# Cross-attention, second phase: one joined row-sum accumulator, and a normalisation in four pieces

## The diff under test

VectorE adds the second accumulator of a group to its first, behind the second tile of the next group (`join_sums`), and TensorE adds up only the first over the keys. The reciprocal and the multiplication are made in four pieces of 128 queries, behind tiles 8 to 11. The high part follows tile 13 instead of 10, the low part tile 16 instead of 12. Counts of `l_done` and `on_done` go by four a group.

```diff
--- before.py
+++ after.py
@@ -413,7 +413,7 @@
         columns_zero, columns_done, rows_full, rows_done, pick_done, ones_done = (
             sem(n) for n in ("columns_zero", "columns_done", "rows_full", "rows_done", "pick_done", "ones_done"))
         sc_full, p_done, pv_done = sem("sc_full"), sem("p_done"), sem("pv_done")
-        sum_dve = sem("sum_dve")
+        sum_dve, joined = sem("sum_dve"), sem("sums_joined")
         l_full, l_done, on_done, on_hi, on_lo = (sem(n) for n in ("l_full", "l_done", "on_done", "on_hi", "on_lo"))
         wo_in = [sem(f"wo_in{b}") for b in range(2)]
         wo_hi, wo_lo, po_out = sem("wo_hi"), sem("wo_lo"), sem("po_out")
@@ -487,19 +487,25 @@
                 dve.tensor_tensor(pick[:, g, :], t.ident[:, g:g + 1].broadcast_to([P, P]),
                                   t.ident[:, DH + g:DH + g + 1].broadcast_to([P, P]), ALU.add).then_inc(pick_done, 1)
 
-            def normalise(g):
+            def normalise(g, qt):
+                c = slice(qt * P, (qt + 1) * P)
                 dve.wait_ge(l_full, g + 1)
-                dve.reciprocal(l_inv[:], pl[:]).then_inc(l_done, 1)
-                dve.wait_ge(l_done, g + 1)
+                dve.reciprocal(l_inv[:, c], pl[:, c]).then_inc(l_done, 1)
+                dve.wait_ge(l_done, g * TT + qt + 1)
                 dve.wait_ge(po_out, g + 1)
-                if g:
+                if g and qt == 0:
                     dve.wait_ge(on_lo, g)
-                dve.tensor_tensor(on[:], po_raw[:], l_inv[:], ALU.mult).then_inc(on_done, 1)
+                dve.tensor_tensor(on[:, c], po_raw[:, c], l_inv[:, c], ALU.mult).then_inc(on_done, 1)
+
+            def join_sums(g):
+
+                dve.wait_ge(sum_dve, (g + 1) * PER)
+                dve.tensor_tensor(sums[:, g % 2, 0], sums[:, g % 2, 0], sums[:, g % 2, 1], ALU.add).then_inc(joined, 1)
 
             def take_outputs(g):
                 dve.wait_ge(pv_done, (g + 1) * PER)
                 if g:
-                    dve.wait_ge(on_done, g)
+                    dve.wait_ge(on_done, g * TT)
                 dve.tensor_copy(po_raw[:], po[:]).then_inc(po_out, 1)
 
             def outputs_lo(g):
@@ -518,11 +524,13 @@
                 else:
                     dve.wait_ge(sum_dve, i - 1)
                     dve.tensor_tensor(s, s, probs[:, i % PS], ALU.add).then_inc(sum_dve, 1)
+                if g and n == 1:
+                    join_sums(g - 1)
                 if g and n == KT - 1:
                     take_outputs(g - 1)
-                if g and n == 8:
-                    normalise(g - 1)
-                if g and n == 12:
+                if g and 8 <= n < 8 + TT:
+                    normalise(g - 1, n - 8)
+                if g and n == 16:
                     outputs_lo(g - 1)
                 while step < steps_before(i + 1):
                     c, k = divmod(step, Quantizer.STEPS)
@@ -532,14 +540,16 @@
                         dve.wait_ge(quant.step, step)
                     quant.instruction(dve, k, w_chunk[:, c % 2])
                     step += 1
+            join_sums(G - 1)
             take_outputs(G - 1)
-            normalise(G - 1)
+            for qt in range(TT):
+                normalise(G - 1, qt)
             outputs_lo(G - 1)
 
         @block.scalar
         def _(act):
             def outputs_hi(g):
-                act.wait_ge(on_done, g + 1)
+                act.wait_ge(on_done, (g + 1) * TT)
                 act.activation(t.onT[:, 0, g, :], on[:], ACT.Copy).then_inc(on_hi, 1)
 
             act.wait_ge(rows_full, 1)
@@ -551,7 +561,7 @@
                     act.wait_ge(pv_done, i - PS + 1)
                     act.wait_ge(sum_dve, i - PS + 1)
                 act.activation(probs[:, i % PS], sc[:, i % SS], ACT.Exp, scale=SCALE).then_inc(p_done, 1)
-                if g and n == 10:
+                if g and n == 13:
                     outputs_hi(g - 1)
             outputs_hi(G - 1)
 
@@ -597,11 +607,10 @@
                     pe.wait_ge(ones_done, 1)
                     pe.wait_ge(rows_done, 1)
                 else:
-                    pe.wait_ge(l_done, g)
-                pe.wait_ge(sum_dve, (g + 1) * PER)
-                for s in range(SUMS):
-                    for h in range(2):
-                        mm = pe.matmul(pl[heads_of(h), :], ones[:], sums[:, g % 2, s, h, :], start=(s == 0), stop=(s == SUMS - 1))
+                    pe.wait_ge(l_done, g * TT)
+                pe.wait_ge(joined, g + 1)
+                for h in range(2):
+                    mm = pe.matmul(pl[heads_of(h), :], ones[:], sums[:, g % 2, 0, h, :], start=True, stop=True)
                 mm.then_inc(l_full, 1)
 
             pe.wait_ge(rows_done, 1)
```

## What the kernel has to compute

```python
x = x + cross_attention(layernorm(x), ctx)      # 512 queries, 8192 keys, 16 heads of 64
    sim  = einsum('bhid,bhjd->bhij', q, k) * scale
    attn = softmax(sim, axis=-1)
    out  = einsum('bhij,bhjd->bhid', attn, v)   # then @ Wo + bo
x = x + ttt_linear_block(layernorm(x))
x = x + fp4_ffn(layernorm(x))
```

## Baseline

| | |
|---|---|
| time, median of 3 | 2378.53 us (2378.07 to 2380.27) |
| time of the profiled execution | 2385.21 us |
| its span | 2383.5 us |
| mean granted TensorE clock | 0.977 |
| busy over the span: TensorE matmuls, VectorE, ScalarE, GpSimd | 94%, 76%, 39%, 18% |
| idle before ScalarE's exponentials (L553), for the scores | 453.0 us in 512 |
| idle before VectorE's additions (L520), for the exponentials | 174.7 us in 496 |
| busy from 1030 to 1100 us (70 us): TensorE, VectorE, ScalarE | 70.00, 55.52, 35.44 us |

### Profiler output for the unedited kernel

One profiled execution on the slowest core, in us unless ns is written; L12 is line 12 of the kernel. 1 busy time (PEld: TensorE's weight loads), 2 busy tenths in 40 slices (PEclk: granted clock), 3 DMA queues, 4 the chain that ended last, 5 costly groups with the idle time before them and its releaser, 6 DMA issues. The chain is left out here.

```text
span 2383.5 us, 38349 instructions
## 1 busy us (share of the span) xinstructions
PE 2250.3 (94%) x15560; PEld 1591.0 (67%) x15560; DVE 1813.3 (76%) x2353; ACT 918.1 (39%) x1305; POOL 429.4 (18%) x410
## 2 busy tenths in 40 slices
PE   4999999999998999999999999999989999979887
PEld 3887777877785555555555555555567889868676
DVE  4788888888888978787878787878756667661676
ACT  3222332323323545455554545554423323423321
POOL 1455463553642200000000000000030000024100
PEclk9999999999998999999999999999999999989898
DMA  6355555555555434434433334333220000060100
GB/s 159 128 184 201 170 196 177 184 201 172 193 179 183 147 116 125 125 121 124 121 121 123 125 117 125 117 124 123 81 70 19 1 1 1 1 223 29 49 1 18
DMA packets 152848, 278.57 MB, mean 117 GB/s; under 512 B 16224, under 2 KB 28512, under 8 KB 152672
## 3 DMA queue, kind: packets, MB, share of 16 engines
q1 hardware_dynamic: 152672, 276.11, 36.4%
HBM read 165.69 MB, written 110.36 MB: 116 GB/s over the span
## 5 line engine op out<-in xcount | busy, mean ns | idle before, releaser
L520 DVE TENSOR_TENSOR sums<-sums,probs 128x1024 f32<-128x1024 f32 x496 | 607.4, 1225 | 175.0 <-ACT probs L553 174.7
L323 DVE TENSOR_REDUCE maxima<-sc 128x2 f32<-128x1024 f32 x512 | 599.2, 1226 | 94.3 <-PE sc L362 94.0
L553 ACT ACTIVATE probs<-sc 128x1024 f32<-128x1024 f32 x512 | 488.4, 1028 | 453.0 <-PE sc L579 453.0
L376 PE MATMUL work_k<-ctxT,wkv 64*128 64x512 f32 x2304 | 618.8, 393 | 32.0 <-POOL ctxT L299 32.0
L378 PE MATMUL work_v<-wkv,ctxT 64*128 64x512 f32 x2304 | 619.0, 393 | 0.0
L376 PEld LDWEIGHTS work_k<-ctxT,wkv 64*128 64x128 f32 x2304 | 427.7, 186 | 120.6 <-POOL ctxT L299 38.4
L591 PE MATMUL po<-probs,v 128*64 128x512 f32 x2048 | 467.5, 598 | 0.0
L378 PEld LDWEIGHTS work_v<-wkv,ctxT 64*128 64x128 f32 x2304 | 427.6, 186 | 4.8
L576 PE MATMUL sc<-q,k_hi 64*128 64x512 f32 x2048 | 420.0, 407 | 0.7 <-ACT max_rows L546 0.7
L591 PEld LDWEIGHTS po<-probs,v 128*64 128x64 f32 x2048 | 135.7, 136 | 267.1 <-issue 196.5
L576 PEld LDWEIGHTS sc<-q,k_hi 64*128 64x128 f32 x2048 | 192.5, 186 | 145.1 <-issue 102.2
(11 more groups left out here) (234 smaller groups left out, 2355.8 us busy)
## 6 DMA issues: line engine op xcount, KB each, us to landing
keys_hi<-k_hi SPq DMA_DIRECT2D x128, 256.0 KB, 2.0
keys_lo<-k_lo SPq DMA_DIRECT2D x128, 256.0 KB, 2.4
values<-v_out SPq DMA_DIRECT2D x32, 1024.0 KB, 4.8
k_hi<-keys_hi SPq DMA_DIRECT2D x128, 256.0 KB, 2.7
k_lo<-keys_lo SPq DMA_DIRECT2D x128, 256.0 KB, 3.0
v<-values SPq DMA_DIRECT2D x128, 256.0 KB, 2.7
ctx_raw<-in_ctx SPq DMA_DIRECT2D x32, 768.0 KB, 9.6
w_raw<-in_L_attn_w SPq DMA_DIRECT2D x8, 1024.0 KB, 13.7
```

What stands on the lines that cost most here:

```text
L323: dve.tensor_reduce(t.maxima[:, j, qt, :, g], sc[:, m % 2], AX.X, ALU.max).then_inc(sc_free, 1)
L376: k = pe.matmul(work_k[:, pair % 2, :], t.wkv[upper, a, c, g * P:(g + 1) * P], ctxT[upper, j % 2, b, c, :], start=first, stop=last)
L520: dve.tensor_tensor(s, s, probs[:, i % PS], ALU.add).then_inc(sum_dve, 1)
L553: act.activation(probs[:, i % PS], sc[:, i % SS], ACT.Exp, scale=SCALE).then_inc(p_done, 1)
```

## A guess before measuring

TensorE was taken to set the second phase's pace: 8 x 0.86 = 6.9 us saved, 0.8 us given back by the pieces at the end, 6.1 us net; 2378.5 - 6.1 = 2372.4 us, range 2370.0 to 2376.5.

## Timing with the edit

The edit hardly moved the run time (-0.21%).

| | before | after |
|---|---|---|
| median of 22 runs each | 2379.4 us | 2375.07 us |
| lowest to highest | 2374.72 to 2386.48 us | 2369.36 to 2380.48 us |
| ratio, 95% interval | | 0.9979 (0.9970 to 0.9988) |
| span of the profiled execution | 2383.5 us | 2375.9 us |

What follows compares the result with a forecast made beforehand.

Steps and rivals of the forecast that it cites:

- Its sum: Whole kernel: 6.9 us saved on TensorE, 0.8 us given back at the end, 6.1 us net, 0.26% less.
- TensorE sets the pace, and the halved additions save 8 x 0.86 us: Second phase: row sums over two accumulators cost TensorE 1.72 us, eight times; one accumulator saves 0.86 us each, 6.9 us.
- The join is free inside the phase: VectorE's 1.23 us addition delays the outputs' copy to about 1003.1; TensorE wants it near 1005.7, so no wait follows.
- A piece of the reciprocal takes 0.95 us: VectorE's reciprocal: about 6.3 ns a column plus 0.14 us fixed, so 128 columns about 0.95 us, four 3.8 us.
- The pieces give back 0.8 us at the end: Behind the last group TensorE idles for the normalised output; four pieces need 4.8 to 5.0 us against 4.1 us.
- The last join is ready just in time: End of the second phase: the last join on VectorE ends just before TensorE asks for it.
- The strongest way to the other side: Pieces of 2.4 instead of 1.2 us use up ScalarE's slack; TensorE stalls about 3.3 us in seven groups, about 2395 us.

## Review

### Why the prediction was right

The main cause of the measured 5.0 us (2.9 to 7.1 us): TensorE, without a gap in the second phase, is spared one of two additions over the keys in each of eight groups, 0.86 us each. The join alone, with the reciprocal left whole, shortened the part of the trace between the first batches and the projection by 6.83 us; the pieces alone lengthened it by 0.77 us; together they gave 6.05 us. The prediction was 2372.4 us, 6.1 us less, faster; measured were 2375.07 us by the median and 0.9979 by the ratio. Its sum agrees with the trace to 0.1 us; the end-to-end figure is 1.1 us smaller, and its interval holds the sum. That interval, 0.12% to 0.30% less, does not settle whether the kernel is faster by over 0.2%, to which the prediction gave a chance of 0.73.

Point by point:

- TensorE sets the pace, and the halved additions save 8 x 0.86 us. Right. The batch with the sums went from 9.23 to 8.37 us, and with the addition made five times to 11.81 us; the time rose by 27.9 us for 32 more additions, 27.5 us by the trace. The two heads' matmuls of one addition take 0.86 us in full fp32, where a pair of score matmuls in fp32r, also by 512 columns, follows the one before in 0.23 us (1004.35 to 1004.58 us in the trace after). The Trainium skill says that true fp32 makes four passes through the array ("FP8 and Floating Point Precision", TensorE Precision Notes). The ratio of 3.7 agrees with that, though the two pairs are also laid out differently in the array.
- The join is free inside the phase. Right in its effect, off in a step: the prediction had VectorE's copy of a group's outputs, which TensorE needs before it writes the next group's, come 1.2 us later. It did not move (0.12 us behind the start of its batch in both traces). VectorE had idled 1.03 us in front of it, and the join took that idle time instead of adding to it; 7.2 us of waits in front of seven copies became 0.2 us. With two more additions of 1.2 us behind every join the copy did come 2.4 us later, with 0.7 us left to TensorE's value products, and still delayed no batch.
- A piece of the reciprocal takes 0.95 us. Right: 0.949 us each, four 3.80 us against 3.35 us whole. The three more instructions cost (4 x 949 - 3351) / 3 = 148 ns each. The Trainium skill has a fixed cost per instruction of VectorE, with about 150 cycles as the measured term of a copy that reads SBUF ("VectorE: DVE Perf Modes", TRN2 errata section); at 0.96 GHz that is 156 ns. The reciprocal reads PSUM, for which the same section's table has 120 cycles, 125 ns; the measured 148 ns lies nearer to 156 ns.
- The pieces give back 0.8 us at the end. Right: 4.86 us against 4.08 us for reciprocal and multiplication, and TensorE's idle time in front of the projection grew from 5.84 to 6.62 us. It eats most of the 0.86 us that the last group's addition saves. By durations, three more reciprocals cost 0.44 us and three more multiplications (4 x 292 - 692) / 3 = 159 ns each, 0.48 us; a part of that is hidden, as each later reciprocal starts some 0.08 us before the multiplication ahead of it ends.
- The last join is ready just in time. Right: it ended at 1724.27 us, and TensorE loaded the ones for the sum at 1724.68 us.
- The strongest way to the other side, a stall because ScalarE waits for all four pieces in the middle of its exponentials. It did not come: a piece costs 1.2 us with its multiplication and not 2.4 us, ScalarE waited 2.33 us (3.41 us at its place before the change), and some 1.5 us of slack were left to the scores that reuse its buffers, where the prediction had 1.4 us. What a stall would have cost, 3.3 us a group by the prediction, no run shows.

The pieces are the part of the change that this kernel could do without: the join alone measured 2373.96 us, ratio 0.9972 (0.9961 to 0.9983). The 0.78 us between the two are seen in the trace; the times, each uncertain by 2 to 3 us, cannot show them.

What stays open: with two more additions on VectorE behind every join the run time rose by 4.4 us, though only 1.1 us are found between the first batches and the projection. In the one profiled execution the part behind the projection was 5.4 us longer and the part ahead of the batches 4.5 us shorter, and the mean granted clock of the runs was a little lower (0.9769 against 0.9781); the cause was not settled.

### What to carry to other kernels

Here one engine was busy without a gap, and work moved off it was worth what it had taken there, 0.86 us an addition. Work moved to an engine that waits was free as long as its result met the next deadline. Read that deadline as the distance from the last operation before it, here the copy of the outputs, to its reader, and not from the busy share (VectorE's was 82% from 770 to 1700 us). Behind the last group nothing runs beside the normalisation, and its time counts: splitting it there lost 0.26 us for each of the three further pieces. An effect of 0.25% under a scatter of 0.5% is settled by distances between like instructions of the trace, which agreed to 0.01 us across executions.

### What the runs showed of the hardware

In the second phase the distances between plain batches are the same to 0.01 us in six traces, and from 770 to 1700 us the granted clock was 1.00 in all six. The scatter of the whole kernel comes from elsewhere: in the profiled executions the part ahead of the batches took 762.7 to 769.1 us, at a granted clock of 0.97 to 0.98, and the part behind the projection 643.2 to 648.6 us, with granted clocks of 0.91 to 0.95 in parts of it. Over the 22 runs after the change the longer ones had the lower mean clock (2369.36 us at 0.980, 2380.48 us at 0.976, a correlation of -0.79); over 25 runs of the kernel before, taken beside the experiments, the correlation is only -0.34, so the clock is not shown to be the whole cause.

VectorE's reciprocal costs about 6.3 ns a column here ((3351 - 949) / 384 = 6.26), six times the multiplication ((692 - 292) / 384 = 1.04 ns).
